# A graph layer on one core: later input rows queued behind the weights, the feed-forward's second layer one row block later, and one VectorE operation for both one-hot tiles

**Trace summary.** How to read it: one execution, slowest core, us unless ns; L and a number is a source line. 1 busy time by engine, 2 the same in 40 slices (tenths; PEclk the granted TensorE clock), 3 DMA queues, 4 the chain that set the end, 5 groups by cost and what they waited for, 6 DMA issues and landing times.

```text
span 1904.7 us, 29705 instructions
## 1 busy us (share of the span) xinstructions
PE 1243.6 (65%) x6487; PEld 942.7 (49%) x6488; DVE 982.9 (52%) x3527; ACT 374.8 (20%) x1175; POOL 830.9 (44%) x899
## 2 busy tenths in 40 slices
PE   1887999765667666665775566657666667465672
PEld 1786778543445444443454344445444445254452
DVE  7899999325434344433443344334444434344457
ACT  6564666320101011010110110101110101101010
POOL 1103054633644545535545455455545454554600
PEclk9898999877777787878778778777878778787885
DMA  8002133422322223223222232222222222222204
GB/s 190 2 2 74 60 97 98 123 77 61 89 72 81 82 74 91 80 64 87 80 74 82 66 89 81 72 82 82 83 80 77 71 85 74 75 80 74 85 14 135
DMA packets 76388, 149.79 MB, mean 79 GB/s; under 512 B 17983, under 2 KB 48415, under 8 KB 75707
## 3 DMA queue, kind: packets, MB, share of 16 engines
q0 software_dynamic: 37536, 102.55, 18.7%
q1 hardware_dynamic: 17190, 25.56, 4.7%
q10 hardware_dynamic: 21606, 21.05, 3.8%
HBM read 132.83 MB, written 12.80 MB: 76 GB/s over the span
## 4 chain that ended last, share of the span: by engine, by line
another core or an unknown queue 28%; issue 27%; PE 24%; DVE 9%; ACT 4%; DMA 2%; SPq 2%; ACTq 1%; POOL 1%; DVEq 0%; POOLq 0%
PE bank L931 7%; PE bank L876 4%; ACT keyB L666 2%; PE bank L921 2%; PE bank L814 2%; DMA bg_t<-in_L_mix_bg 2%; PE bank L806 2%; PE bank L798 1%; SPq L364 1%; PE bank L899 1%; PE bank L702 1%; DVE big_g L1504 1%; SPq L363 1%; PE bank L754 1%
## 5 line engine op out<-in xcount | busy, mean ns | idle before, releaser
L470 POOL DMA_INDIRECT gath<-table,col_of x782 | 749.5, 958 | 740.6 <-SPq L366 485.9
L921 PE MATMUL bank<-vv,w_sb 128*128 128x125 f32 x1600 | 255.1, 306 | 253.7 <-issue 252.5
L876 PE MATMUL bank<-gath,onehot 128*128 x926 | 255.1, 398 | 192.0 <-remote 121.9
L1311 DVE TENSOR_SCALAR onehot<-iota_b,row_of,minus_row 128x128 bf16 x926 | 252.2, 318 | 240.3 <-PE bank L876 121.2
L921 PEld LDWEIGHTS bank<-vv,w_sb 128*128 128x128 f32 x1600 | 231.2, 220 | 261.8 <-issue 259.5
L931 PE MATMUL bank<-w_sb,keyB 128*125 128x256 f32 x800 | 284.3, 531 | 78.9 <-ACT keyB L666 78.9
L931 PEld LDWEIGHTS bank<-w_sb,keyB 128*125 128x125 f32 x800 | 214.4, 275 | 150.3 <-ACT keyB L666 101.5
L876 PEld LDWEIGHTS bank<-gath,onehot 128*128 x926 | 90.0, 97 | 347.7 <-issue 264.8
L666 ACT ACTIVATE keyB<-bank,b_sb 128x125 f32<-128x125 f32 x400 | 108.6, 379 | 552.8 <-remote 469.1
L1341 DVE SCALAR_TENSOR_TENSOR WT<-bank,norm,WT 125x256 f32<-125x256 f32 x50 | 24.2, 484 | 333.1 <-ACT WT L674 138.7
L674 ACT ACTIVATE WT<-bank,norm 125x256 f32<-125x256 f32 x50 | 23.7, 474 | 749.7 <-issue 441.0
(11 more groups left out here) (295 smaller groups left out, 1607.4 us busy)
## 6 DMA issues: line engine op xcount, KB each, us to landing
gath<-table,col_of POOLq DMA_INDIRECT x782
onehot<-in_x ACTq DMA_DIRECT2D x50, 125.0 KB
parts<-table ACTq DMA_DIRECT2D x50, 125.0 KB
h_s<-in_x ACTq DMA_DIRECT2D x50, 125.0 KB
big_g<-in_x SPq DMA_DIRECT2D x5, 1120.0 KB
table<-parts SPq DMA_DIRECT2D x50, 112.0 KB
out<-big_g SPq DMA_DIRECT2D x8, 560.0 KB
w_sb<-in_L_ffn_w SPq DMA_DIRECT2D x2, 1024.0 KB
```

What stands on the lines that cost most here:

```text
L470: g.indirect_dma_start(out=gath[:, t % NB, :], out_offset=None, in_=table[:, :], in_offset=bass.IndirectOffsetOnAxis(ap=col_of[:, t:t + 1] ...
L876: last = t.matmul(bank[0][:, 0:PART], onehot_g[:, hot_slots, u * 128:(u + 1) * 128].rearrange("p a r -> p (a r)"), gath_g[:, slots, u * PA ...
L921: last = t.matmul(bank[5 + k // 4][:, (k % 4) * P:(k % 4 + 1) * P], w1_sb[:, c, k * 128:(k + 1) * 128], zT[:, c, :], start=c == 0, stop=c ...
L1311: last = nc.vector.tensor_scalar(onehot_g[:, slots, u * 128:(u + 1) * 128].rearrange("p a r -> p (a r)"), iota_b[:, :], row_of[:, bass.ds( ...
```

**Old kernel.**

- median of 3 runs: 1913.51 us (1909.16 to 1940.95)
- profiled execution, own time: 1906.49 us
- its span: 1904.7 us
- mean granted TensorE clock: 0.816
- busy: PE, DVE, POOL, ACT: 1243.6, 982.9, 830.9, 374.8 us

**Reference program.**

```python
xn = layernorm(x)
# graph convolution
h = norm * (xn @ W.T + bias)              # norm = rsqrt(1 + degree)
gnn = norm * (segment_sum(h[dst], src) + h)
# linear attention and gate
q, k, v = split(xn @ Wqkv); k = softmax(k, over nodes)
out = q @ (k.T @ v)                       # 8 heads of 32
gate = sigmoid(gelu(ln(xn) @ Wg1 + bg1) @ Wg2 + bg2)
mix = out * gate @ Wproj + bproj
x = x + gnn + mix
# feed-forward, on the KEEP = 3124 rows with the largest weight
z = layernorm(x); wz = z @ wr + br
y = gelu(z @ w1 + b1) @ w2 + b2           # 256 -> 1024 -> 256
out = x + z + where(selected, y * wz, 0)
```

**Patch.** Four edits. The row chunks from the third on are issued once all the weights of the opening have landed. The second row statistics come with fewer blocks between (squares two to a step, guess at step 16). TensorE runs the second layer of block w-2 ahead of the first layer of block w-1, where it ran the second layer of block w-1 behind its first; VectorE takes the result one block later, and the loop starts one block later. The two one-hot operations of a visit become one over 256 elements with broadcast inputs.

```diff
@@ -70,7 +70,8 @@
 HIST_AT = (8, 17, 23)
 STATS_FIRST, STATS_NEXT = 30, 40
 REFINED = 2
-GUESS_AT = 21
+GUESS_AT = 16
+WEIGHTS_AT = 2
 KEYS_AT = 47
 FIRST_LANES = (NB + LANES - 1) // LANES
 USED_LANES = (NBLK * GROUP + LANES - 1) // LANES
@@ -314,6 +315,8 @@
             for to, of in ((e_int, src_s), (col_of, dst_s)):
                 sp.dma_start(to[0:EP:EP // (GROUPS * SPARE), EW:EW + 1], of).then_inc(s["edges"], 16)
             for q in range(NXL):
+                if q == WEIGHTS_AT:
+                    sp.wait_ge(s["wmain"], 16 * 7)
                 for lo, hi in halves:
                     sp.dma_start(big_g[lo:hi, q * XCH:(q + 1) * XCH, :],
                                  x_v[lo:hi, q * XCH:(q + 1) * XCH, :]).then_inc(s_x[q], 16)
@@ -586,10 +589,12 @@
                     gate_out(m - 1)
                 if m == GUESS_AT:
                     guesses(1, STATS_FIRST, NW)
-                if STATS_FIRST + m < NW:
+                if STATS_FIRST + m < STATS_NEXT:
                     squares(STATS_FIRST + m)
-                if STATS_NEXT + m < NW:
                     means(STATS_NEXT + m)
+                for w in range(STATS_NEXT, NW):
+                    if m == STATS_NEXT - STATS_FIRST + (w - STATS_NEXT) // 2:
+                        squares(w)
             activated(NW - 1)
             gate_out(NW - 1)
 
@@ -931,21 +936,18 @@
                     last = t.matmul(bank[7][0:P, 0:C], hid[:, k, :], w2_sb[:, k, :], start=k == 0, stop=k == HC - 1)
                 last.then_inc(s["yp"], 1)
 
-            def window(w, j, nth, first=False, last=False):
-
-
-                if not first:
+            def window(w, j, nth, back=2, last=False):
+                if back > 0:
                     sums(w, j, nth)
                     turn_z(w - 1)
                 if not last:
                     attention(w + 1)
-                if not first:
+                if back > 1:
+                    down(w - 2)
+                if back > 0:
                     up(w - 1)
-                if not first:
-                    down(w - 1)
                 if not last:
                     project(w + 1)
-
 
             t.wait_ge(s["wload"], 16 * 8)
             t.wait_ge(s["due"], 1)
@@ -964,11 +966,14 @@
                      start=True, stop=False, skip_group_check=True)
             attention(0)
             project(0)
-            window(0, 0, 0, first=True)
-            with t.Fori(0, NPAIR - 1) as i:
+            window(0, 0, 0, back=0)
+            window(1, 1, 0, back=1)
+            with t.Fori(1, NPAIR - 1) as i:
+                window(i * 2, 0, i)
                 window(i * 2 + 1, 1, i)
-                window(i * 2 + 2, 0, i + 1)
+            window(NW - 2, 0, NPAIR - 1)
             window(NW - 1, 1, NPAIR - 1, last=True)
+            down(NW - 2)
 
             count_marks(NW - 1)
             t.matmul(bank[2][0:P, 0:(1 << COARSE) - 1], ident_b[0:P, 0:P], zeros_b[0:P, 0:(1 << COARSE) - 1],
@@ -1307,12 +1312,11 @@
                         v.compute_val(value)
                     v.wait_ge(s["visits"], made)
                     slots = bass.ds(made % HOTS, 1)
-                    for u in range(GROUP):
-                        last = nc.vector.tensor_scalar(
-                            onehot_g[:, slots, u * 128:(u + 1) * 128].rearrange("p a r -> p (a r)"),
-                            iota_b[:, :], row_of[:, bass.ds(q * GROUP + u, 1)], row_base,
-                            ALU.subtract, ALU.is_equal)
-                    last.then_inc(s["oh"], 1)
+                    nc.vector.scalar_tensor_tensor(
+                        onehot_g[:, slots, :].rearrange("p a (u r) -> p (a u) r", u=GROUP),
+                        iota_b[:, :].rearrange("p (a r) -> p a r", a=1).to_broadcast([128, GROUP, 128]), row_base,
+                        row_of[:, bass.ds(q * GROUP, GROUP)].rearrange("p (u r) -> p u r", r=1).to_broadcast([128, GROUP, 128]),
+                        ALU.subtract, ALU.is_equal).then_inc(s["oh"], 1)
 
             def base_of(m):
                 return big_g[0:P, bass.ds(m, 1), :].rearrange("p a c -> p (a c)")
@@ -1381,14 +1385,14 @@
                 nc.vector.tensor_tensor(y_all[:, bass.ds(m, 1), :].rearrange("p a c -> p (a c)"), bank[7][0:P, 0:C],
                                         b2_bc[:, :], ALU.add).then_inc(s["yv"], 1)
 
-            def window(w, j, nth, first=False, last=False):
+            def window(w, j, nth, back=2, last=False):
                 bounds = None if last else bounds_of(w + 1)
                 normed(w)
                 if not last:
                     gated(w + 1)
                     hots(w + 1, bounds)
-                if not first and not last:
-                    fed(w - 1)
+                if back > 1:
+                    fed(w - 2)
                 if not last:
                     mixed(w + 1, 1 - j, nth)
 
@@ -1418,10 +1422,12 @@
             step(nc.vector.tensor_scalar(high, high, -0x80000000, None, ALU.bitwise_or))
             step(nc.vector.tensor_tensor(marks_i, marks_i, high, ALU.bitwise_xor))
             step(nc.vector.memset(thr[:, :], 0.0))
-            window(0, 0, 0, first=True)
-            with at_head(nc.vector, 0, NPAIR - 1) as i:
+            window(0, 0, 0, back=0)
+            window(1, 1, 1, back=1)
+            with at_head(nc.vector, 1, NPAIR - 1) as i:
+                window(i * 2, 0, i)
                 window(i * 2 + 1, 1, i + 1)
-                window(i * 2 + 2, 0, i + 1)
+            window(NW - 2, 0, NPAIR - 1)
             window(NW - 1, 1, NPAIR, last=True)
             v.wait_ge(s["base"], 2 * NW)
```

**Predicted.** No engine was taken to fill the loop; TensorE's own order sets its end. 1913.5 - 82 (GELU wait) - 5 (opening) = 1826, a few us back for gathers arriving just in time: 1830 us, range 1770 to 1890.

**After the run.** The edit saved 7.0% of the run time.

| | before | after |
|---|---|---|
| median | 1912.7 us (10 runs, 1891.6 to 1946.38) | 1773.74 us (10 runs, 1769.66 to 1779.87) |
| ratio | | 0.9302, 95% interval 0.9268 to 0.9336 |
| profiled span | 1904.7 us | 1774.9 us |
| mean granted clock | 0.816 | 0.840 |

The medians differ by 139 us; the ratio compares only runs that were not in the chip's slower state, and gives 7.0%. 83 us were forecast, and the time lies inside the stated range (1770 to 1890) by less than 4 us.

What follows compares the result with a forecast made beforehand.

Steps and rivals of the forecast that it cites:

- the wait for the GELU: Loop: TensorE's idle time before the second layer, 1.68 us a block, goes with its input a block old: 82 us.
- the opening: Start to 350 us: most of VectorE's 7.6 us loss behind the last small weight comes off the end; counted 5 us.
- the one-hots: VectorE in the loop: one operation for two saves some 0.2 us a visit, mostly in slack; counted 0.
- the slow stretch of the first layer: Loop: first-layer matmuls about 2 us apart with no wait shown, 224 us in all; cause unknown, length kept.
- the gain grows by a few us a block if work done ahead overlaps: Loop: possible extra gain if work ahead of the slow stretch overlaps it, a few us a block; not in the sum.
- The strongest way to the other side: Loop: slow stretch lasts until gathers pause, saved wait lengthens it, projection delayed; about 1905 us; within 2% had 0.2.

Runs made afterwards that it cites:

- order alone: The kernel before with only the second layer of block w-2 moved ahead of the first layer of block w-1: 1774.61 us, ratio 0.9263.

**Why the direction was right and the size short.**

The forecast had three parts: 82 us for the wait for the GELU, 5 us for the opening, nothing for the one-hots. It left the slow stretch of the first layer and the length of every matmul as they were. Its time of 1830 us was 56 us too long.

**The main cause is TensorE's order in a block, and it works in two ways.** Before, the second layer of a row block ran straight behind the first layer of the same block. One block later and ahead of the first layer, with nothing else changed, the kernel took 1774.61 us against 1773.74 us with all edits.

- **The wait for the GELU, forecast 82 us.** The page before has 78.9 us of idle time on TensorE in front of the second layer, ended by ScalarE; after, 0.4 us. With the second layer one block later but still behind the first layer, which removes this wait and keeps the place, the kernel took 1825.13 us, 91 us less than before. This term held.
- **The place, forecast 0, measured 51 us.** This is the term that was mis-sized. The forecast took the slow stretch as it was, the stretch of the first layer in which matmuls come about 2 us apart with no wait shown, and gave no value to what stands ahead of it. With the late second layer ahead of the first layer and not behind it, the kernel took 1773.74 us and not 1825.13.

TensorE's busy and idle time in the three kernels, over the whole span in us, shows where each part comes from:

| | before | late, behind the first layer | late, ahead of it (after) |
|---|---|---|---|
| second layer, busy | 284.3 | 261.2 | 194.8 |
| second layer, idle | 78.9 | 28.2 | 0.4 |
| first layer, busy | 255.1 | 253.5 | 282.2 |
| first layer, idle | 253.7 | 224.3 | 224.9 |
| sums, busy | 255.1 | 263.4 | 282.2 |
| sums, idle | 192.0 | 197.8 | 184.9 |
| projection, busy | 52.5 | 54.4 | 70.1 |
| all matmuls, busy | 1243.6 | 1239.0 | 1227.4 |
| span | 1904.7 | 1818.6 | 1774.9 |

Of the 129.8 us between the first and the last span, 16.2 are busy time and 113.6 idle time. The step to the late second layer is 86.1 us, of which the wait for ScalarE is 77.5 (78.9 to 1.4). The step from behind to ahead is 43.7 us: 32.1 idle and 11.6 busy. Idle time falls most inside the second layer, which the slow stretch no longer reaches (28.2 to 0.4), and in the sums (197.8 to 184.9). A few other lines, in the opening above all, change by up to 20 us each and nearly cancel.

As far as busy time shows it, the granted clock is the smaller part of what the place gives. The windows of the kernel before show it (us: the stretch, its length, busy PE, PEld, DVE, ACT, POOL, then the granted clock, DMA share, GB/s). They follow one block from the end of its sums, at 1004 us:

```profile
1004.00:1008.00 4.00, 4.00 (x36) 3.90 (x36) 2.13 (x7) 0.74 (x2) 2.88 (x3) 1.00 0.35 100
1008.00:1012.00 4.00, 0.93 (x7) 0.84 (x7) 3.28 (x16) 0.00 (x0) 3.00 (x4) 1.00 0.35 98
1012.00:1020.00 8.00, 1.92 (x5) 1.15 (x4) 0.70 (x3) 0.45 (x2) 3.74 (x4) 0.55 0.28 82
1020.00:1028.00 8.00, 7.26 (x21) 5.72 (x21) 4.26 (x16) 1.71 (x7) 1.92 (x2) 0.59 0.23 65
```

TensorE starts at the full 2.4 GHz. From 1008 us it is busy less than a quarter of the time, the granted clock falls to 0.55, near the lower level of 1.2 GHz, and it is still 0.59 over the 8 us in which the second layer runs. The same stage of a block after the change has its second layer in the first stretch:

```profile
1013.00:1018.00 5.00, 4.95 (x30) 4.36 (x31) 2.81 (x10) 0.74 (x2) 3.78 (x5) 1.00 0.35 102
...
1022.00:1028.00 6.00, 0.64 (x2) 0.57 (x2) 0.00 (x0) 0.00 (x0) 3.04 (x4) 0.64 0.33 96
1028.00:1034.00 6.00, 5.59 (x22) 4.92 (x22) 4.14 (x9) 2.27 (x8) 0.00 (x0) 0.51 0.00 0
```

Now the second layer has the full clock. Its mean matmul fell from 490 ns behind the first layer to 399 ns ahead of it, and its busy time by 66 us. But the rest of the first layer, the projection and the sums then pay: their busy time rose by 28.7, 15.7 and 18.8 us, which gives nearly all of it back.

The prediction had seen the sign of this: it read that the second layer took 6.56 and 5.23 us in two blocks "while the clock sinks", and wrote that the gain grows by a few us a block if work done ahead overlaps. It then counted that as 0. The trace of before held a bound for the clock alone: the projection, with matmuls of the same 256 f32 columns, was busy 0.262 us for each (52.5 us for 200), the second layer 0.355 us (284.3 for 800), so some 74 us, if nothing else had paid.

**The wait for the GELU was not time that the GELU takes.** ScalarE needs 1.1 us for four of its operations there. Of the 78.9 us before, five waits of 4.7 to 15.9 us make 38.8, and the median is 0.9 us. In the block with the 6.71 us, the first layer's last matmuls ran at 1047 us, and ScalarE began its first GELU, which needs only the first 16 of the 32, at 1053:

```profile
1046.89 0.54 PE L921 MATMUL bank<-vv,w_sb 128*128 128x125 f32 x2 [1.18 <-issue]
1052.95 0.62 ACT L666 ACTIVATE keyB<-bank,b_sb 128x125 f32<-128x125 f32 x2 [15.77 <-remote]
```

Over the 50 blocks before, ScalarE began a median of 9.2 us after the 16 matmuls that it needs had ended (0.04 us after the change). So this wait and the slow stretch come together, and 1.68 us a block, a mean over many short waits and a few long ones, held as a sum for all that.

**The strongest way to the other side did not come.** It said that the slow stretch lasts until the gathers pause, so that a saved wait only lengthens it. In both layers together, TensorE's idle time with no wait shown was 252.5 us before, 249.5 with the second layer late but behind the first, and 224.2 with it ahead. So it did not grow, and it shrank once more work stood ahead of the stretch. With half the bytes in each gather and the old order the kernel took 1948.48 us where its partner with whole rows took 1963.11 on the same chip, and the idle time in the first layer was 288.6 us. The bytes of the gathers are not what holds the stretch. But its first half, that the stretch lasts as long as the gathers run, fits the traces: before the change there are 138 gaps over 0.8 us with no wait shown between the sums of one block and those of the next, and 137 of them lie within 2.7 us of a gather. Of the 711 us behind the 38th matmul, 174 lie farther from one. After the change it is 127 of 128 gaps. No run changed the number of gathers or their time, so this is an association and not a cause shown.

**The opening, forecast 5 us, gave nothing measurable.** With its edits alone the kernel took 1918.65 us against 1916.09, ratio 1.0021 (0.9958 to 1.0084). The step that failed is that VectorE's 7.6 us could come off the end because VectorE is busy 48 to 49 of every 50 us to 350 us. That reading holds only from 200 us on: from 50 to 100 us it is 42.0 us and from 100 to 150 us 45.5. In the profile of that kernel VectorE loses the time again while it waits for TensorE's key matmuls (12.5 us, where it was 2.8), and at the end of the opening it waits 36.7 us for TensorE in any case (38.6 before). The trace shows one execution each, and the end of the first sums lies at 414.2 us with all edits and at 423.0 with the opening alone, so a gain of a few us there could not be told.

**The one-hots, forecast 0, alone cost 0.7%.** With the one operation for both tiles alone the kernel took 1930.54 us against 1916.09, ratio 1.0069 (1.003 to 1.0108). One operation took 486 ns, not the 416 ns of the 250-element row that the forecast went by, and replaces two that overlap, each 318 ns long but 272 ns of busy time (252.2 us over 926). So it saves 0.06 us a visit and not the 0.2 us of the forecast. VectorE's idle time before it rose from 240.3 to 309.0 us: the forecast that this is slack was right in kind. The loss stands in TensorE's wait for the GELU, 119.3 us where it was 78.9, in a profile that is 40.1 us longer. With the second layer one block later this wait is gone, which fits that the loss doesn't show there; why the wait grew stays open.

**What stays open** is the slow stretch itself. Counting gaps over 0.8 us with no wait shown, its first gap comes after a median of 37 to 39 matmuls past the end of the sums in eight kernels, whether those matmuls are first layer alone (before, 39) or second layer and then first (after, 39; order alone, 37). 41 to 46 of the 49 blocks of a trace have such a gap. In time it begins a median of 5.7 us past the sums before and 6.8 us after, and within one trace the time scatters more than the count (by 14 to 22% against 2 to 8%, one standard deviation, over the blocks whose first gap comes between the 20th and the 64th matmul). So its start goes by the place in TensorE's program behind the inner loop of the sums, more than by time or by kind of work. The Trainium skill, in "Runtime: NRT & Kernel Launch", section "Instruction fetch mechanics", says that a taken branch to a target outside the pages at hand forces a DMA fetch of the target page before execution can continue. The trace doesn't bear out that the gaps are such fetches: from 520 to 1700 us, with some 40 blocks, the instruction queue q8 moves no packet before or after the change, and q14 moves 7 packets before and 9 after. What makes TensorE issue so slowly there, and ScalarE begin so late, no run here shows.

**What to carry to other kernels.**

When TensorE has a slow stretch at a fixed place in its loop, ask what work can run ahead of it. Here 16 matmuls a block, moved from behind it to ahead of it, were worth 51 us, beside 91 us for moving them off their wait. Read what such a move gives from busy and idle time of all lines together: the moved matmuls alone gained 66 us of busy time through the clock, and TensorE as a whole 12. A wait for another engine's result is worth its idle time when the consumer moves one iteration later, and the place that the consumer moves to is a decision of its own. Look also at how that idle time is spread, as a mean can hide a few long waits with another cause. A wait that vanishes on a busy engine is a gain only if that engine closes the stage; look for the last wait of the stage first.

**What was not expected of the hardware.**

- The slow stretch begins after nearly the same number of matmuls behind the inner loop, a median of 37 to 39, in all eight kernels, and hits whatever work stands there; in it matmuls come about 2 us apart.
- The gaps lie where gathers run: 137 of 138 before the change within 2.7 us of one. Yet halving the bytes of each gather (512 bytes a row, 149.79 to 100.77 MB in all) moved the time by 0.9% only (ratio 0.9914, 0.9872 to 0.9956).
- In the kernel before, ScalarE began its first GELU of a block a median of 9.2 us after the matmuls that it needs had ended; after the change, 0.04 us.
- A VectorE operation on 256 bf16 elements with two broadcast inputs took 486 ns, more than the 416 ns of one on 250 f32 elements, and little less than the 544 ns of busy time of the two bf16 operations of 128 elements that it replaced.
